# Twelve one-column memsets at the head of VectorE's program, in a two-layer graph-attention kernel

**Profiler page.** One profiled execution on the slowest core, in us unless ns is written; L12 is line 12 of the kernel. 1 busy time (PEld: TensorE's weight loads), 2 busy tenths in 40 slices (PEclk: granted clock), 3 DMA queues, 4 the chain that ended last, 5 costly groups with the idle time before them and its releaser, 6 DMA issues.

```text
span 139.4 us, 3024 instructions; the slowest of 8 cores (138.1 to 139.4 us)
## 1 busy us (share of the span) xinstructions
PE 132.7 (95%) x914; PEld 122.7 (88%) x914; DVE 119.4 (86%) x444; ACT 104.5 (75%) x287; POOL 24.3 (17%) x36
## 2 busy tenths in 40 slices
PE   7899999999999999999999999999999999999880
PEld 7278989998999999999999999999999999987660
DVE  0699799999998999899999899959899689999640
ACT  4080599999999989999999779487930688894840
POOL 2346203000837000000000000000531301333000
PEclk9999999999999999999999999999999999999998
DMA  4999854000000000000000000000000000000412
GB/s 116 200 284 330 209 123 101 0 2 2 0 5 0 0 0 5 0 0 2 0 7 0 0 0 5 0 0 0 0 5 2 0 2 0 0 5 0 151 70 83
DMA packets 5063, 5.96 MB, mean 43 GB/s; under 512 B 948, under 2 KB 3380, under 8 KB 5048
## 3 DMA queue, kind: packets, MB, share of 16 engines
q1 hardware_dynamic: 5040, 5.77, 15.1%
q10 hardware_dynamic: 8, 0.01, 0.0%
HBM read 4.73 MB, written 1.05 MB: 41 GB/s over the span
## 4 chain that ended last, share of the span: by engine, by line
PE 92%; DMA 2%; DVE 2%; issue 1%; ACT 0%; DVEq 0%; ACTq 0%
PE ps L1466 41%; PE ps L1510 8%; PE ps L1580 7%; PE ps L1635 5%; PE ps L1656 5%; PE ps L1550 5%; PE ps L1538 5%; PE ps L1491 4%; PE ps L1679 3%; PE ps L1531 3%; DMA x_in<-in_x 2%; PE ps L1569 2%; PE ps L1668 1%; PE ps L1650 1%; PE ps L1460 1%
## 5 line engine op out<-in xcount | busy, mean ns | idle before, releaser
L1466 PE MATMUL ps<-Wo_lo,cat_hi 128*128 128x258 f32 x64 | 18.4, 287 | 0.0
L1466 PE MATMUL ps<-Wo_hi,cat_hi 128*128 128x258 f32 x64 | 18.1, 283 | 0.0
L1466 PE MATMUL ps<-Wo_hi,cat_lo 128*128 128x258 f32 x64 | 18.1, 283 | 0.0
L968 ACT ACTIVATE work<-work,row_min_h 128x256 f32<-128x256 f32 x32 | 16.1, 528 | 0.0
L1002 ACT ACTIVATE work<-ps 128x512 f32<-128x512 f32 (+1 forms) x21 | 12.3, 587 | 4.7 <-PE ps L1538 3.2
L873 POOL TENSOR_TENSOR rstd_y<-var_eps_y,half_neg 128x2 f32<-128x2 f32 (+1 forms) x5 | 3.3, 661 | 65.0 <-DVE var_eps_y L1253 65.0
L1262 DVE CUSTOM_DVE_ANT_0 work<-work,mask_first 128x256 f32<-128x256 f32 x36 | 13.5, 418 | 1.2 <-ACT work L961 1.2
L1466 PE MATMUL ps<-probsT_lo,val_hi 128*128 128x256 f32 x48 | 14.3, 297 | 0.0
L1303 DVE SCALAR_TENSOR_TENSOR work<-work,ps 128x512 f32<-128x512 f32 (+1 forms) x21 | 13.6, 652 | 0.5 <-ACT work L1008 0.3
L961 ACT ACTIVATE work<-ps,fcol_heads 128x256 f32<-128x256 f32 x32 | 13.6, 506 | 0.0
L1466 PE MATMUL ps<-probsT_hi,val_hi 128*128 128x256 f32 x48 | 13.4, 279 | 0.0
(11 more groups left out here) (153 smaller groups left out, 388.1 us busy)
## 6 DMA issues: line engine op xcount, KB each, us to landing
x_in<-in_x SPq DMA_DIRECT2D x4, 256.0 KB, 7.0
work<-in_L_gnn_W_heads SPq DMA_DIRECT2D x4, 256.0 KB, 5.9
work<-in_L_gnn_W_out SPq DMA_DIRECT2D x3, 256.0 KB, 7.6
out<-x_in SPq DMA_DIRECT2D x3, 256.0 KB, 2.0
adj_sb<-in_adj SPq DMA_DIRECT2D x1, 256.0 KB, 7.6
y_centred<-in_L_gnn_W_out SPq DMA_DIRECT2D x1, 256.0 KB, 10.8
late<-in_L_gnn_a_out SPq DMA_DIRECT2D x1, 256.0 KB, 10.9
Wu<-in_L_gnn_w SPq DMA_DIRECT2D x1, 256.0 KB, 8.5
```

The costliest lines, as they stand in the source:

```text
L968: nc.scalar.activation(probs_of(n, g)[:, m, :], probs_of(n, g)[:, m, :], ACT.Exp, scale=-1.0, bias=row_min[n][:, g, m:m + 1], accum_out=ro ...
L1466: ins = nc.tensor.matmul(out_ap, l, r, start=first and i == 0, stop=final and i == 2)
```

**Starting point.**

- median of 3 runs: 140.97 us (140.74 to 141.09)
- the profiled execution: 141.16 us
- span of its slowest core, core 4: 139.4 us (all cores 138.1 to 139.4)
- granted TensorE clock, by core: 0.984 to 0.998 of full
- busy: TensorE / VectorE / ScalarE / GpSimd: 95% / 86% / 75% / 17% of the span
- chain that ended last, by engine: TensorE 92%, DMA 2%, VectorE 2%

**Reference program.**

```python
h = relu(layernorm(x))
x = x + L0(h)            # GAT, 4 heads of 256, then merge GAT, elu, FFN, layernorm
h = relu(layernorm(x))
x = x + L1(h)            # one GAT of width 128, joined with its own projection

def gat(x, W, a):        # every attention of L0; L1's is of the same form
    Wh = x @ W
    f1, f2 = Wh @ a[:O], Wh @ a[O:]
    e = leaky_relu(f1[:, None] + f2[None, :])
    attn = softmax(where(adj > 0, e, -1e9))
    return attn @ Wh
```

**Change tried.** A buffer of 128 partitions x 12 float32 is allocated between `a_rows` and `ones`. VectorE writes zero to each of its twelve columns, one memset each, before its first wait. No instruction reads the buffer.

```diff
@@ -514,6 +514,7 @@
         fold = sb("fold", [P, K * F + 2 * KH])
 
         a_rows = sb("a_rows", [P, 2 * D])
+        lead_in = sb("lead_in", [P, 12])
         ones = sb("ones", [P, P])
@@ -1438,6 +1439,8 @@
+            for i in range(12):
+                nc.vector.memset(lead_in[:, i:i + 1], 0.0)
             dve.wait_ge(constants_made, CONSTANTS)
```

**After the run.** The kernel now needs 0.74% less time.

| | before | after |
|---|---|---|
| median | 141.19 us (140.74 to 141.57, 6 runs) | 139.94 us (139.81 to 140.67, 6 runs) |
| the profiled execution | 141.16 us | 140.67 us |
| span of its slowest core | 139.4 us (core 4) | 138.9 us (core 0) |
| spans of all cores | 138.1 to 139.4 us | 137.0 to 138.9 us |

The ratio is 0.9926, with a 95% interval of 0.9899 to 0.9954: the kernel is faster by 0.74%, or 1.04 us of 141.19. (The two medians lie 1.25 us apart; every ratio here is taken over all runs but those that a lower clock on some of the cores made over 10% longer, and can differ a little from the ratio of the medians.)

A forecast was written before the change was run, and what follows sets the result against it. The prediction took the start to be bound by the load of graph 0's rows, landing at 4.11 us, with the memsets hidden behind it. The sum was 0.0 us, so 141.0 us as before, range 140.5 to 141.7 us.

The forecast's parts named there:

- The memsets hide in the first load's wait: At VectorE's start: twelve memsets cost at most 1.8 us, end by 2.5 us, and the load lands 1.6 us later.
- the bound of 1.8 us: At VectorE's start: twelve memsets at 0.15 us each, VectorE's smallest operation on 128x1, even one after the other.
- None of it lies on the path that sets the end: the sum is 0.0 us.: Whole kernel: the memsets end before graph 0's rows land at 4.11 us, so they add 0.0 us to the end.
- TensorE's 92% of the chain that ended last: Whole kernel: TensorE holds 92% of the chain and sees the same semaphore releases, as the change touches no semaphore.
- Code loads move, and that can only cost: Along VectorE's program: twelve more instructions move the code loads, the strongest way to a slower kernel, up to 141.7 us.
- The price, 0.74 us for one load: Instruction queues: 15 packets in 11.2 us, an estimated 0.74 us each, if waited for in full while TensorE lacks work.
- Moved buffers may be a little dearer or cheaper: Buffers named after the new one: a move of 48 bytes per partition could make accesses dearer or cheaper; not priced.
- the rivals: Explanations set against the moved code fetch: later buffers moved by 48 bytes quicken the store, or memsets help at the start.
- early work: Rival at VectorE's start: memsets help as work before the first load lands; moved to 14 us, ratio 1.00; no chance given.

**Why the prediction was wrong.**

The forecast was 141.0 us, no change, with a range down to 140.5 us; measured were 139.94 us against 141.19 us before, ratio 0.9926 (0.9899 to 0.9954). The main cause: the twelve instructions moved the last fetch of VectorE's code, one packet of 8 KB on the instruction queue, out of the last two stores of the kernel. The kernel ends when SyncE has seen all 32 increments that tell of these stores' landing. With the packet among the stores, this final wait was 2.4 to 2.7 us; with the packet earlier (by 4.5 us on core 4) it was 1.4 to 1.5 us, on all eight cores.

- *The memsets hide in the first load's wait.* Right. They took 0.37 us, well under the bound of 1.8 us, and VectorE then waited 3.57 us more for the first load. (The 0.15 us of that bound is not VectorE's smallest of this shape, as the trace also has operations of 0.08 us; nothing hangs on it.)
- *"None of it lies on the path that sets the end: the sum is 0.0 us."* This step failed. It followed the added instructions' own time, and closed the sum with the engines. It left out the last 3.3 us of the span, after VectorE's last result, in which no engine works and the final store sets the end. In that stretch the sum should have had a term of about -1.1 us: on the average core it lasted 3.36 us before and 2.25 us after, as the last increment came 1.0 to 1.3 us behind the one before it, and after the change 0.01 to 0.06 us. TensorE's 92% of the chain that ended last was no guide here, as that chain ends with VectorE's last result.
- *Code loads move, and that can only cost.* That the points of the code loads move was right, and it is the cause. But it was named as a cost alone and put at nothing in the sum. The price, 0.74 us for one load that an engine waits for in full, was for something else than what happened, a load that holds back a store's increment; that it is of the same order is luck. The sign was taken from a premise that the trace refutes: that no code load was costing anything yet. One was. A shift of the fetch points can take a cost away as well as bring one.
- *Moved buffers may be a little dearer or cheaper.* With the buffer alone, and no memset, the kernel took 140.91 us, against 140.93 us before on the same chip, ratio 0.9985 (0.9966 to 1.0004): no share of the gain is shown. With the memsets alone, and no buffer moved, it took 139.97 us, ratio 0.9926: all of it.

What told it from the rivals: twelve memsets put in an idle stretch at 14 us gave the gain as well (ratio 0.9905, final wait 1.6 us on the slowest core), so early work isn't the cause. The same twelve behind VectorE's last step, where they stand behind nearly all of the program, left the packet among the stores (ratio 0.9981, final wait 2.1 us). Four memsets at the head moved the packet by only about 1 us, ahead of the stores' data, and gave about half (ratio 0.9958, interval 0.9934 to 0.9983): there the last store took longer to issue, 0.38 to 0.98 us instead of 0.36 us, and VectorE stood 0.4 us longer before its last results.

Shown is that the packet's place, set by how many instructions of VectorE stand ahead of it, decides the final wait. That the packet is VectorE's code is read from its queue and from its moving with VectorE's instructions. How one packet holds an increment back is read from the traces, not tested by itself. On cores 1 and 7 of the kernel before, the packet took 1.45 and 1.30 us, and the last row of the store started only as it ended. On core 0 it took 0.31 us, and the last increment was written at 136.7 us, yet it landed at 137.76 us, 1.15 us behind the others. The Trainium skill, "DMA: Bandwidth & Descriptors", section "Queues, rings and completion order", has queue row 14 for runtime work, refills of code among it, on the same 16 DMA engines that carry the other queues, and says that a semaphore increment lands only after every earlier write of that DMA engine, across its queues. By that rule core 0's increment waited for the code packet's own write. The trace does not contradict it, as the increment landed 1.35 us after the packet began; but the packet's record ends 1.04 us before the landing, so the trace does not confirm it either.

Where the time stood could have been read from the trace of before: the final wait of 2.5 us, in the DMA view of that stretch one instruction packet among the store's, and stores of half the size that took longer to land than the larger ones (KB each, median us from issue to landing):

```profile
out<-x_in SPq DMA_DIRECT2D x3, 256.0 KB, 2.0
out<-x_in SPq DMA_DIRECT2D x2, 128.0 KB, 2.3
```

How far twelve instructions would move the packet could not be read there.

**What to carry to other kernels.**

Read the tail of the span as a stage of its own: what ends the last store, and which packets of other queues lie inside it. If an instruction packet lies there, cheap instructions of the engine whose code it is, ahead of the end, may move it, as twelve did here. Try the count, since four gave about half of what twelve gave, and look again after any later edit of that engine's program. By the same token, when a small edit changes the time by under 1% with no reason in the edit, compare where the instruction packets fall before believing in another cause.

**What the runs showed of the hardware.**

- With one packet of 8 KB on the instruction queue, 0.31 to 1.45 us long, among the last two stores, the last of their 32 increments came 0.98 to 1.30 us behind the one before it on every one of eight cores.
- A packet of 8 KB came at a point fixed by how much of VectorE's program had gone by, also at the very end, where the kernel has almost nothing left to run: at 136.4 to 137.6 us in the kernel before, at 135.3 to 135.7 us with four memsets at the head and at 131.8 to 133.8 us with twelve. The Trainium skill, "Runtime: NRT & Kernel Launch", section "Instruction fetch mechanics", says that an engine's sequencer fetches the next block in order while the current one runs, and that crossing a block is mostly hidden. The packet's moving with the count of instructions agrees with a fetch in order; "mostly hidden" did not hold for this one, which cost about 1.0 us.
- With four memsets at the head, VectorE itself stood 0.4 us longer before its last results (1.25 against 0.87 us), in a row that names TensorE although the release had come 0.4 us before. The 8 KB packet started 0.7 to 1.0 us later; that the two belong together is not shown.
- With the packet just ahead of the last store's data, the issue of that store took up to 0.98 us instead of 0.36 us.
- Twelve no-operations written into VectorE's program left no trace in it: 572 instructions on core 0 as before, and the last 8 KB packet at 136.3 to 137.5 us, among the stores as before.
